# Attention pooling over 16 images: transfers of one half by 4096 columns, a store for each half, additions of 2048 columns

### What is the reference?

```python
def _L0_conv_ref(x, w1, b1, w2, b2):          # x: (16, 256, 128, 128) float32
    n, c, h, w = x.shape
    xf = x.reshape(n, c, h * w)
    logits = jnp.einsum('ncs,c->ns', xf, w1) + b1
    attn = jax.nn.softmax(logits, axis=-1)
    pooled = jnp.einsum('ncs,ns->nc', xf, attn)
    ctx = jnp.einsum('oc,nc->no', w2, pooled) + b2
    return x + ctx[:, :, None, None]
```

### What does the change do?

A slot, a load and a store are now one half by 4096 columns (2 MB, with rows of 16 KB) instead of two halves by 2048 (2 MB, rows of 8 KB). The first 8192 columns of the first sample come as six transfers of both halves. The last pair of slots of each later sample is loaded in pieces of 2048 columns, of one half each. In the last sample a load follows the store after the one that it waits for, elsewhere the second after it, as before. Additions of the context are 2048 columns long. The exponentials have three buffers; the product of the first half goes to the logits' buffer instead of to one of its own, so TensorE waits for the chunk's products and not for its exponentials. A wait of ScalarE and one of VectorE are gone. At the first context ScalarE makes four additions (8192 columns) ahead of the next exponentials instead of four of 1024.

```diff
-    GROUP = 2048
-    PER = GROUP // CHUNK
-    GROUPS = H * W // GROUP
-    TOTAL = SAMPLES * GROUPS
+    UNIT = 4096
+    PER = UNIT // CHUNK
+    UNITS = H * W // UNIT * HALVES
+    TOTAL = SAMPLES * UNITS
     SLOTS = 13
-    LOGIT_BUFS = 3
-    EXP_BUFS = 2
+    ADD = 2048
+    ADDS = H * W // ADD
+    URGENT = UNIT // ADD
+    BUFS = 3
     ROUND = 2
-    LEAD = 4
-    QUEUED = 2
-    URGENT = 4
...
+    def unit(n, g, h):
+        return n * UNITS + g * HALVES + h
+    EARLY = [(0, BANK), (BANK, CHUNK), (CHUNK, ADD), (ADD, UNIT), (UNIT, UNIT + ADD), (UNIT + ADD, 2 * UNIT)]
+    EARLY_UNITS = 2 * HALVES
+    def load_in_pieces(u):
+        return u >= UNITS and u % UNITS >= UNITS - HALVES
+    def store_in_pieces(u):
+        return u // UNITS in (0, LAST) and u % UNITS < HALVES
...
+    def queued(u):
+        return 1 if u >= TOTAL - UNITS else 2
...
-        xs = sb("xs", [P, SLOTS, HALVES, GROUP])
-        exps = sb("exps", [P, EXP_BUFS, CHUNK])
-        products = sb("products", [P, CHUNK])
+        xs = sb("xs", [P, SLOTS, UNIT])
+        exps = sb("exps", [P, BUFS, CHUNK])
...
+        def to_add(n, q, h):
+            at = q * ADD % UNIT
+            return xs[:, unit(n, q * ADD // UNIT, h) % SLOTS, at:at + ADD]
...
+            def load(u):
+                if not load_in_pieces(u):
+                    load_piece(u, 0, UNIT, slot_loaded)
+                    return
+                load_piece(u, 0, ADD, slot_loaded)
+                if u % HALVES == HALVES - 1:
+                    for v in range(u + 1 - HALVES, u + 1):
+                        load_piece(v, ADD, UNIT, second_loaded)
+
+            def store_piece(u, lo, hi):
+                n, h, cols = columns(u, lo, hi)
+                q = cols.stop // ADD
+                if h == 0:
+                    sp.wait_ge(first_half_added, n * ADDS + q)
+                elif q <= URGENT:
+                    sp.wait_ge(urgent_half_added, n * URGENT + q)
                 else:
...
+                    sp.wait_ge(second_half_added, n * (ADDS - URGENT) + q - URGENT)
+                sp.dma_start(out_v[:, n, h, cols], xs[:, u % SLOTS, lo:hi]).then_inc(slot_stored[u % SLOTS], DONE)
+
+            def store(u):
+                if store_in_pieces(u):
+                    lo = u % HALVES * ADD
+                    for h in (1, 0):
+                        store_piece(u // HALVES * HALVES + h, lo, lo + ADD)
                 else:
...
+                    store_piece(u, 0, UNIT)
...
-            for j in range(TOTAL):
-                store(j)
-                if QUEUED <= j < TOTAL - SLOTS + QUEUED:
-                    sp.wait_ge(slot_stored[(j - QUEUED) % SLOTS], stores_signalled(j - QUEUED))
-                    load(j - QUEUED + SLOTS)
...
+            following = SLOTS
+            for u in range(TOTAL):
+                store(u)
+                while following < TOTAL and following - SLOTS + queued(following) <= u:
+                    before = following - SLOTS
+                    sp.wait_ge(slot_stored[before % SLOTS], stores_signalled(before))
+                    load(following)
+                    following += 1
...
-                for k in range(URGENT, CHUNKS):
-                    nc.gpsimd.tensor_scalar(resident(n, k, 1), resident(n, k, 1), context[:, n % ROUND, 1:2], None,
+                for q in range(URGENT, ADDS):
+                    nc.gpsimd.tensor_scalar(to_add(n, q, 1), to_add(n, q, 1), context[:, n % ROUND, 1:2], None,
...
-                if c >= LOGIT_BUFS:
-                    pe.wait_ge(exp_ready, c + 1 - LOGIT_BUFS)
+                if c >= BUFS:
+                    pe.wait_ge(chunk_pooled, c + 1 - BUFS)
...
                 act.wait_ge(min_ready, c + 1)
-                if c >= EXP_BUFS:
-                    act.wait_ge(chunk_pooled, c + 1 - EXP_BUFS)
...
             for n in range(SAMPLES):
-                if n > 0:
-                    for k in range(LEAD):
-                        add_context(n - 1, k)
+                lead = 0 if n == 0 else 2 * URGENT if n == 1 else URGENT
+                for q in range(lead):
+                    add_context(n - 1, q)
...
-                    if n > 0 and k + LEAD < CHUNKS:
-                        add_context(n - 1, k + LEAD)
+                    if n > 0 and k % 2 == 1 and lead + k // 2 < ADDS:
+                        add_context(n - 1, lead + k // 2)
...
-                if c > 0:
-                    dve.wait_ge(chunk_pooled, c)
                 dve.wait_ge(exp_ready, c + 1)
-                for h, scratch in enumerate((products[:, :], exps[:, c % EXP_BUFS, :])):
-                    last = nc.vector.scalar_tensor_tensor(out=scratch, in0=resident(n, k, h), scalar=1.0,
-                                                          in1=exps[:, c % EXP_BUFS, :], op0=ALU.mult, op1=ALU.mult,
+                for h, products in enumerate((logits, exps)):
+                    last = nc.vector.scalar_tensor_tensor(out=products[:, c % BUFS, :], in0=resident(n, k, h), scalar=1.0,
+                                                          in1=exps[:, c % BUFS, :], op0=ALU.mult, op1=ALU.mult,
...
```

More of the change, by code:

```diff
@@ L36, in context_block_kernel, with loads_signalled, second_pieces, stores_signalled @@
     out_v = out.rearrange("n (h p) a b -> p n h (a b)", p=P)
[L40 to L53, removed]
+    def unit(n, g, h):
[6 more added lines that the diff above has]
+        return u // UNITS in (0, LAST) and u % UNITS < HALVES
+    def loads_signalled(u):
+        return DONE * sum(1 for i in range(u % SLOTS, u + 1, SLOTS) if i >= EARLY_UNITS)
+    def second_pieces(u):
+        return DONE * sum(1 for i in range(u % SLOTS, u + 1, SLOTS) if load_in_pieces(i))
+    def stores_signalled(u):
+        return DONE * sum(2 if store_in_pieces(i) else 1 for i in range(u % SLOTS, u + 1, SLOTS))
+    def queued(u):
+        return 1 if u >= TOTAL - UNITS else 2
     with ExitStack() as ctx:
@@ L77, in context_block_kernel @@
         context = sb("context", [P, ROUND, HALVES])
-        w2_rows = xs[:, SLOTS - 1, 0, 0:HALVES * C].rearrange("p (h c) -> p h c", h=HALVES)
-        identity = xs[:, SLOTS - 1, 1, 0:P]
-        logits = ctx.enter_context(nc.psum_tensor("logits", [P, LOGIT_BUFS, CHUNK], F32))
+        w2_rows = xs[:, SLOTS - 1, 0:HALVES * C].rearrange("p (h c) -> p h c", h=HALVES)
+        identity = xs[:, SLOTS - 1, HALVES * C:HALVES * C + P]
+        logits = ctx.enter_context(nc.psum_tensor("logits", [P, BUFS, CHUNK], F32))
         transposed = ctx.enter_context(nc.psum_tensor("transposed", [P, HALVES, C], F32))
@@ L95, in context_block_kernel @@
         w2_copied = sem("w2_copied")
-        first_bank_loaded = sem("first_bank_loaded")
+        early_loaded = [sem(f"early_loaded{i}") for i in range(len(EARLY))]
         slot_loaded = [sem(f"slot_loaded{s}") for s in range(SLOTS)]
@@ L117, in resident @@
         def resident(n, k, h, lo=0, hi=CHUNK):
-            j = n * GROUPS + k // PER
             at = k % PER * CHUNK
-            return xs[:, j % SLOTS, h, at + lo:at + hi]
+            return xs[:, unit(n, k // PER, h) % SLOTS, at + lo:at + hi]
+        def to_add(n, q, h):
+            at = q * ADD % UNIT
+            return xs[:, unit(n, q * ADD // UNIT, h) % SLOTS, at:at + ADD]
         @block.sync
         def _(sp):
[L124 to L132, removed]
-                else:
[L134 to L142, removed]
-                else:
[L144 to L156, removed]
@@ L158, in _, with columns @@
-            for j in range(SLOTS):
-                if j == SLOTS - 1:
-                    sp.wait_ge(w2_transposed, HALVES * HALVES)
-                load(j)
-            for j in range(TOTAL):
-                store(j)
-                if QUEUED <= j < TOTAL - SLOTS + QUEUED:
-                    sp.wait_ge(slot_stored[(j - QUEUED) % SLOTS], stores_signalled(j - QUEUED))
-                    load(j - QUEUED + SLOTS)
-            for j in range(TOTAL - SLOTS, TOTAL):
-                sp.wait_ge(slot_stored[j % SLOTS], stores_signalled(j))
+            def columns(u, lo, hi):
+                n, i = divmod(u, UNITS)
+                g, h = divmod(i, HALVES)
+                return n, h, slice(g * UNIT + lo, g * UNIT + hi)
@@ new lines, in load_piece @@
+            def load_piece(u, lo, hi, landed):
+                sp.dma_start(xs[:, u % SLOTS, lo:hi], x_v[:, *columns(u, lo, hi)]).then_inc(landed[u % SLOTS], DONE)
+            def load(u):
[6 more added lines that the diff above has]
+                        load_piece(v, ADD, UNIT, second_loaded)
@@ new lines, in store @@
+            def store(u):
[3 more added lines that the diff above has]
+                        store_piece(u // HALVES * HALVES + h, lo, lo + ADD)
+                else:
+                    store_piece(u, 0, UNIT)
+            for i, (lo, hi) in enumerate(EARLY):
+                first, at = lo // UNIT * HALVES, lo // UNIT * UNIT
+                sp.dma_start(xs[:, first:first + HALVES, lo - at:hi - at],
```

(68 more changed lines are left out.)

### What did one profiled run look like?

One profiled execution on the slowest core, in us unless ns is written; L12 is line 12 of the kernel. 1 busy time (PEld: TensorE's weight loads), 2 busy tenths in 40 slices (PEclk: granted clock), 3 DMA queues, 4 the chain that ended last, 5 costly groups with the idle time before them and its releaser, 6 DMA issues.

```text
span 1291.0 us, 8284 instructions
## 1 busy us (share of the span) xinstructions
PE 1005.1 (78%) x2204; PEld 443.3 (34%) x2204; DVE 999.8 (77%) x1747; ACT 580.1 (45%) x785; POOL 646.8 (50%) x198
## 2 busy tenths in 40 slices
PE   9989787878778697786887778777788787878740
PEld 5434333324233343333333333332333333333320
DVE  6989887888679777887868787787777877878660
ACT  2355453535435354453544445444353543545441
POOL 0075653908438092470925619175290752908437
PEclk9989898998989989898988989989799887998875
DMA  9989999999999999999999999999999999999969
GB/s 360 419 328 402 426 425 421 426 421 427 424 427 427 427 426 427 428 422 425 427 426 428 426 427 428 426 427 427 428 426 426 427 426 424 416 425 425 425 277 405
DMA packets 76351, 537.69 MB, mean 416 GB/s; under 512 B 5136, under 2 KB 5392, under 8 KB 15888
## 3 DMA queue, kind: packets, MB, share of 16 engines
q1 hardware_dynamic: 75344, 536.89, 99.3%
q10 hardware_dynamic: 960, 0.26, 0.1%
HBM read 268.70 MB, written 268.44 MB: 416 GB/s over the span
## 4 chain that ended last, share of the span: by engine, by line
DMA 52%; DVE 23%; PE 10%; issue 7%; POOL 6%; ACT 1%; SPq 0%; POOLq 0%; DVEq 0%
DMA xs<-in_x_dram 26%; DMA out_dram<-xs 25%; PE logits L203 8%; DVE products L299 8%; DVE exps L299 6%; DVE logits L290 6%; POOL xs L179 6%; DVE xs L333 3%; PE mapped L214 2%; DVE products L314 0%; POOLq L55 0%; ACT exps L243 0%; ACT xs L255 0%; DVE context L326 0%; SPq L134 0%
## 5 line engine op out<-in xcount | busy, mean ns | idle before, releaser
L203 PE MATMUL logits<-xs,neg_w 128*128 128x512 f32 x2048 | 972.2, 635 | 127.5 <-DMA xs<-in_x_dram 127.5
L179 POOL TENSOR_SCALAR xs<-xs,context 128x1024 f32<-128x1024 f32 x192 | 646.2, 3383 | 635.3 <-DVE context L326 635.3
L203 PEld LDWEIGHTS logits<-xs,neg_w 128*128 128x128 f32 x2048 | 411.0, 204 | 675.9 <-issue 490.5
L243 ACT ACTIVATE exps<-logits,neg_max 128x1024 f32<-128x1024 f32 x256 | 285.0, 1113 | 583.3 <-DVE logits L290 583.3
L290 DVE TENSOR_SCALAR_CACHE_REDUCE logits<-logits,neg_b 128x1024 f32<-128x1024 f32 x256 | 329.7, 1288 | 211.8 <-PE logits L203 211.8
L255 ACT ACTIVATE xs<-xs,context 128x1024 f32<-128x1024 f32 x256 | 285.4, 1137 | 99.1 <-DVE context L326 99.1
L299 DVE SCALAR_TENSOR_TENSOR products<-xs,exps 128x1024 f32<-128x1024 f32 x256 | 318.3, 1243 | 0.6
L299 DVE SCALAR_TENSOR_TENSOR exps<-xs,exps 128x1024 f32<-128x1024 f32 x256 | 313.7, 1226 | 0.0
L214 PE MATMUL mapped<-pooled,w2T 128*128 128x1 f32 x128 | 29.4, 351 | 113.2 <-DVE products L314 113.2
L214 PEld LDWEIGHTS mapped<-pooled,w2T 128*128 128x128 f32 x128 | 28.5, 328 | 126.0 <-issue 126.0
L333 DVE TENSOR_SCALAR xs<-xs,context 128x1024 f32<-128x1024 f32 x64 | 70.0, 1154 | 0.6
(11 more groups left out here) (15 smaller groups left out, 13.4 us busy)
## 6 DMA issues: line engine op xcount, KB each, us to landing
out_dram<-xs SPq DMA_DIRECT2D x126, 2048.0 KB, 27.5
xs<-in_x_dram SPq DMA_DIRECT2D x110, 2048.0 KB, 24.5
xs<-in_x_dram SPq DMA_DIRECT2D x35, 1024.0 KB, 23.0
out_dram<-xs SPq DMA_DIRECT2D x4, 1024.0 KB, 4.8
xs<-in_x_dram SPq DMA_DIRECT2D x2, 512.0 KB, 5.0
xs<-in_L_conv_w_dram ACTq DMA_DIRECT2D x1, 256.0 KB, 10.5
neg_w<-in_L_conv_w_dram ACTq DMA_DIRECT2D x1, 1.0 KB, 4.3
neg_b<-in_L_conv_b_dram ACTq DMA_DIRECT2D x1, 0.5 KB, 6.7
```

Source lines behind the costliest of these rows:

```text
L179: nc.gpsimd.tensor_scalar(resident(n, k, 1), resident(n, k, 1), context[:, n % ROUND, 1:2], None, ALU.add).then_inc(second_half_added, 1)
L203: last = nc.tensor.matmul(logits[:, c % LOGIT_BUFS, b * BANK:(b + 1) * BANK], neg_w1[:, h:h + 1].to_broadcast([P, P]), resident(n, k, h, b ...
L243: nc.scalar.activation(exps[:, c % EXP_BUFS, :], logits[:, c % LOGIT_BUFS, :], ACT.Exp, bias=neg_max[:, n % ROUND, k:k + 1], scale=-1.0, a ...
```

### What were the times without the change?

| | before |
|---|---|
| median of 3 runs, us | 1290.34 (1289.5 to 1292.37) |
| profiled execution, its own time, us | 1292.81 |
| span of the profile, us | 1291.0 |
| data moved, MB, and mean rate | 537.69, 416 GB/s |
| packets | 76351 |
| busy: TensorE, VectorE, ScalarE, GpSimd | 78%, 77%, 45%, 50% |
| chain that ended last: transfers | 52% |

### Did it help?

Run time went up by 4.3%.

| | before | with the change |
|---|---|---|
| median, us | 1292.05 (5 runs, 1289.50 to 1293.25) | 1346.46 (5 runs, 1343.26 to 1353.25) |
| profiled execution: own time, span, us | 1292.81, 1291.0 | 1353.25, 1351.4 |
| packets, mean rate | 76351, 416 GB/s | 43815, 398 GB/s |
| VectorE busy, us | 999.8 | 1196.4 |
| GpSimd busy, us | 646.8 | 579.2 |

The ratio is 1.043, with a 95% interval of 1.0409 to 1.0451: the kernel is 54 us slower. The profiled execution of the changed kernel is the slowest of its five, so the two spans lie 60 us apart.

The account below looks back on a forecast made before the run. Transfers were taken to bound the kernel, with sixteen DMA engines busy from 160 to 1160 us. The sum was 1290.3 - 8 - 4 + 1, about 1279 us, with 1267 to 1288 us for 8 in 10.

Parts of the forecast that it names:

- The step that failed: From 160 to 1160 us transfers bound; computing has slack (VectorE 283 of 360 us), so removing waits and fusing additions gains nothing.
- The rival that was named: Loads usable only as both halves of 4096 columns; contexts 1 us late, 16 us over 16 samples, about 1295 us; slower 0.09.
- The product in the logits' buffer: No term of its own; from 160 to 1160 us removing waits was said to be worth nothing.
- The gap before the last context: At 1237 to 1249 us about 10 us are lost; loads one store earlier close most of it, 8 us.
- The rate of 16 KB rows: All transfers: rows of 16 KB instead of 8 KB halve the packets; taken as 0.3%, 4 us, priced by no row.
- The first context: Queue gap at 68 to 76 us stays; the first store waits for an addition of 2048 columns, about 1 us more.

### Why was the prediction wrong?

The forecast was 1279 us, 13 us faster than the 1292.05 us measured beside the change; measured were 1346.46 us.

**The main cause, not in the forecast.** The change makes GpSimd's additions of the context 2048 columns long instead of 1024. With those alone cut back, the changed kernel took 1299.83 instead of 1346.46 us; with those alone lengthened, the kernel before took 1375.58 instead of 1292.14 us. While GpSimd adds, VectorE's products and additions wait within their instructions: the first product of a chunk took 3.52 instead of 1.22 us, a chunk 5.80 instead of 3.50 us, the second of two additions 6.47 instead of 1.29 us, and VectorE was busy for 1196 instead of 1000 us. The Trainium skill, page "SBUF — State Buffer", section "Who interferes with whom", says that a VectorE instruction with two SBUF inputs contends with a GpSimd instruction that reads SBUF, and that tensor_scalar, the operation of VectorE's additions here, can enter a mode with two ports, which contends with GpSimd too. The traces agree: products and additions stretch, and the pass over the logits, in PSUM, stays at 1.29 us.

**The step that failed** was the first one, that computing has slack in the steady part, so that fusing additions is worth nothing there. It took the slack from VectorE's busy time (283 of 360 us) and took it as fixed. The durations belonged to GpSimd's additions of 1024: steps of 3.5 us in lockstep with VectorE's chunks, visible in the trace before, where the addition takes 2.84 us alone and 3.51 us at the median beside VectorE. A cost of zero for longer additions was not read from any row. With the change VectorE is busy for 910 of 1000 us in the middle, and the transfers fall from 426 to 405 GB/s. Between them stand ScalarE's additions, which take turns with exponentials that wait for VectorE: a store waits for one of them for up to 30.6 us, and for up to 22.9 us with GpSimd's additions cut back.

**The rival that was named** was not the main cause, but its price was of the right size for what lies beneath. It had loads of 4096 columns deliver four chunks at once and contexts come 1 us too late, 16 us in all, 1295 us. With GpSimd's additions cut back the middle of the kernel, from 160 to 1160 us, lost 12 to 14 us more than before, and with the product's buffer undone too some 11 us, at 418 to 422 GB/s and with more slack on VectorE than before. The last context gave 8 us of it back, so these kernels took 1299.83 and 1297.8 us. Its mechanism is not shown: in the second of them TensorE waited for loads no longer than before (121.5 against 127.5 us), while SyncE's waits for ScalarE's additions grew from 159 to 833 us in all. That the transfers and ScalarE's longer additions cost this is what is left over, not a separate test of either.

**The product in the logits' buffer** was counted as nothing. With the old buffers and waits put back, and GpSimd's additions long, the kernel went from a ratio of 1.043 to 1.035, some 10 us. The product holds the logits' buffer until it is done, and TensorE waited 120.5 us for that. Beside short additions of GpSimd the same step went from 1.0059 to 1.0035, some 3 us, which is not clear of noise.

**The gap before the last context (8 us forecast)** did not close in the changed kernel as it was: the 12 us from 1298 to 1310 us ran at 158 GB/s, 7.6 us lost, where the kernel before ran at 62 GB/s and lost 10.3 us. So 2.7 us came back.

```profile
1298.00:1310.00 12.00, 2.37 (x10) 1.78 (x8) 9.74 (x23) 3.97 (x5) 2.51 (x1) 0.74 0.37 158
```

With GpSimd's additions cut back, what is lost behind 1160 us fell from 13.2 to 5.5 us, so there the term was sized rightly. In the kernel before with only the last loads one store earlier, the gap carried transfers worth 8.1 us more, but the stretch ahead lost 5.0 us and the time fell only from 1292.95 to 1291.69 us.

**The rate of 16 KB rows (4 us forecast)** was not set apart by any run. From 0 to 64 us, nearly all of it loads, the rate was 396 instead of 389 GB/s, worth 1.1 us, but the first loads were cut up differently too; single stretches of 10 us reached 433 to 436 GB/s, in the kernel before 431. No more than this speaks for the 4 us.

**The first context (1 us of delay forecast)** came at 76.8 instead of 73.0 us, and 12.6 us more than before were lost from 64 to 160 us. With GpSimd's additions cut back it came at 76.4 us and 5 us more were lost; with the product's buffer undone too it came at 74.2 us, so about 2 us of the delay go with that buffer.

### What carries over to other kernels?

Before an instruction is made longer on GpSimd, ask which VectorE instructions run at that time and use two SBUF inputs or are plain SBUF additions: fewer and longer instructions save GpSimd a little (36.1 us for six instead of 41.1 us for twelve) and can cost VectorE far more. Beside long ones VectorE's own additions are better few, as each but the first of a sample was stopped for 5.2 us. Look at minimum and maximum of a group, not only at its mean: a median that stays and a maximum that doubles was here a wait inside the instruction, which no list of waits showed. A slack read from busy time holds only while the neighbours' instructions keep their size.

### What did the runs show of the hardware that was not expected?

The time for which GpSimd's addition keeps VectorE out grows much faster than its length. An addition of 1024 columns takes 2.84 us alone, and the longest stops beside it were 0.9 us, for a product (2.13 less 1.22 us) as for an addition of VectorE (1.61 less 0.74 us). One of 2048 columns takes 5.43 us alone. It kept products out for 3.4 us: the joint step is 5.80 us, less 2.36 us from the start of the first product to the end of the second, and the longest product is longer than the usual one by 4.62 - 1.22 = 3.40 us. It kept VectorE's additions out for 5.2 us: 5.92 instead of 0.75 us for 1024 columns, 6.47 instead of 1.29 us for 2048. With 1024 columns the stop hides behind the pass over the logits (1.28 us); with 2048 a chunk takes 2.3 us more, and most of VectorE's additions a whole step of GpSimd's.

The Trainium skill, page "SBUF — State Buffer", section "Terms", calls the shared pair of ports a lock that is held for the full instruction. The stops of VectorE's additions beside 2048 columns, 5.2 of 5.43 us, nearly agree; those of the products, 3.4 of 5.43 us, and all stops beside 1024 columns, at most 0.9 of 2.84 us, do not, and the measurement decides here. The lengths that the trace records for GpSimd are rough, but the products' stop and the additions' were measured on VectorE beside the same instructions. Why they differ no run shows.
